# The ends of all stages of a four-layer graph network: barriers of semaphores alone, without GpSimd's DRAIN

## Chip, cores and metric

The kernel runs on one core of a Trainium2 chip. The metric is the device time of one execution in microseconds; the time of the kernel before is the median of three executions.

## What is computed

Four layers on a graph of 50000 nodes with 128 features (`x`) and 12500 edges (`src`, `dst`, edge features of 128, one edge weight). Each layer's output is added to its input and normalized over the features. The edges are few against the nodes, so most rows of a layer have no edge term.

```
x = layernorm(x + relu([x, sum_dst x[src], sum_dst edge_attr] @ W0.T + b0))            # layer 0
x = layernorm(x + gat(x))        # layer 1: attention over edges and self loops, batch norm, relu, + x
h = x @ W_neigh.T + b                                                                  # layer 2
s = (h + sum_dst([h[src], |h[dst] - h[src]|] @ W_edge.T + b)) / max(count, 1)
x = layernorm(x + [x, s] @ W_lin.T + b)
m = x[src] * edge_attr * mlp(weight) * cutoff(weight)                                  # layer 3
x = layernorm(x + softplus_shifted(prod_dst(m) @ W3 + b3))
```

## The kernel before, in words

The program is written engine by engine: each stage opens an `nc.Block()`, in which the five engines have an instruction stream each, and they wait for one another on semaphores. Node rows are worked in 98 groups of 512 rows, edges (sorted by their end on the chip) in 25 groups of up to 512, 98 tiles of 128 in all. A dense part runs over all nodes as if they had no edge; an "ends" part works out the rows of the nodes at which edges end, and writes them over the dense rows.

The stages follow one another in `program`, and each has its own buffers and semaphores. In order: `constants` (Block at line 250), `sort_edges` (337), the edge rows beside dense layer 0 (`run_stages`, 181), `layer0_ends` (1343), `attention` (1543), `batch_norm` (1757), `compose` beside dense layer 1 (181), `layer1_ends` (1830), `ahead` (gathers for layer 2) beside the last dense layer (181), `layer2_ends` (2009), and layer 3 beside the second half of its dense part (181). That makes 11 Blocks and, at 11 of the `with stage(nc)` ends, the clearing of the semaphores that the stage had used (the last Block is followed by two such ends, `constants` by none).

GpSimd issues the indirect DMAs, one per tile of 128 rows, whose descriptors are made in software: gathers by edge numbers in the first dense stage (lines 765, 776, 788), in `attention` (1556), `ahead` (1277) and layer 3 (2309), and scatters of finished rows in `layer0_ends` (1372), `layer1_ends` (1893), `layer2_ends` (2031) and layer 3 (2323). Where it scatters, its stream ends with waits for all scatters to have landed; where it only gathers, other engines wait for the data, and its stream ends behind the last issue. Sorting, `batch_norm` and `compose` have no DMA from GpSimd. SyncE issues all other loads and stores.

What stands at the end of a stage comes from two places. The end of a Block makes every engine drain and meet the others (the first barrier). Then `stage` clears its semaphores and has all engines meet again (the second barrier):

```python
        yield ctx, semaphore
        if used:
            nc.clear_and_free_semaphores(used)      # line 76
            nc.all_engine_barrier()                 # line 77
```

In the program that is built, a barrier is this: ACT, PE, DVE and SP each run a DRAIN that adds one to a semaphore "gather", and then wait for the semaphore "release"; GpSimd (POOL) runs a DRAIN, waits for "gather" to be 4, and adds 4 to "release". Line 76 is on GpSimd alone: a DRAIN that carries the range of semaphores to reset, and EVENT_SEMAPHORE_RANGE_CLEAR. In the rows, POOLq, SPq and so on are the sequencers of the engines, where DRAIN and EVENT_SEMAPHORE run; an engine's sequencer can be ahead of its engine.

Of the kernel before, what the change touches and what calls it, by code (L numbers as in the profile page):

```python
# [63 lines left out]
@contextmanager  # L64
def stage(nc):

    used = []

    def semaphore(name):
        used.append(nc.alloc_semaphore(name))  # L70
        return used[-1]

    with ExitStack() as ctx:
        yield ctx, semaphore
        if used:
            nc.clear_and_free_semaphores(used)
            nc.all_engine_barrier()


def rounds(engine, full, slots, body, tail=None):  # L80
# [40 lines left out]
def reused(g, slots=2):  # L121

    return not isinstance(g, int) or g >= slots
# [54 lines left out]
def run_stages(nc, sh, edge_stage=None, node_stage=None, unrolled=False, per_step=PER_STEP):  # L178


    with nc.Block() as block:
        def drive(engine, name):
            programs = [stage_[name](engine) if stage_ and name in stage_ else ([], None)
                        for stage_ in (edge_stage, node_stage)]
            (edge_parts, edge_end), (node_parts, node_end) = programs
            both_groups(engine, sh, edge_parts, node_parts, unrolled=unrolled or name == "gpsimd",
                        per_step=per_step)
            if edge_end:
                edge_end()
            if node_end:  # L190
                node_end()

        @block.sync
        def _(sp):
            drive(sp, "sync")

        @block.tensor
        def _(pe):
            drive(pe, "tensor")

        @block.scalar
        def _(act):
            drive(act, "scalar")

        @block.vector
        def _(dve):
            drive(dve, "vector")

        @block.gpsimd
        def _(pool):  # L210
            drive(pool, "gpsimd")
# [13 lines left out]
def constants(nc, ctx, semaphore, sh):  # L225

    c = {}

    def sb(name, shape, dt):
        c[name] = ctx.enter_context(nc.sbuf_tensor(name, shape, dt))  # L230
        return c[name]

    sb("iota_i", [128, 128], I32)
    sb("part_i", [128, 1], I32)
    sb("rank_i", [128, 128], I32)
    sb("iota", [128, 128], F32)
    sb("part", [128, 1], F32)
    sb("ident", [128, 128], F32)
    sb("to_next", [128, 128], F32)
    sb("to_last", [128, 128], F32)  # L240
    sb("onesb", [128, 128], BF16)
    sb("ones", [128, 128], F32)
    sb("zerosb", [128, 129], BF16)
    sb("ln_eps", [128, 1], F32)
    sb("ln_eps4", [128, 1], F32)
    sb("part_next", [128, 1], F32)
    sb("part_last", [128, 1], F32)
    iota_made = semaphore("iota_made")
    iota_cast = semaphore("iota_cast")
    with nc.Block() as block:  # L250
        @block.gpsimd
        def _(pool):
            pool.iota(c["iota_i"][:, :], pattern=[[1, 128]], base=0, channel_multiplier=0).then_inc(iota_made, 1)
            pool.iota(c["part_i"][:, :], pattern=[[0, 1]], base=0, channel_multiplier=1).then_inc(iota_made, 1)
            pool.iota(c["rank_i"][:, :], pattern=[[1, 128]], base=0, channel_multiplier=128).then_inc(iota_made, 1)

        @block.vector
        def _(dve):
            dve.wait_ge(iota_made, 3)
            dve.tensor_copy(c["iota"][:, :], c["iota_i"][:, :]).then_inc(iota_cast, 1)  # L260
            dve.tensor_copy(c["part"][:, :], c["part_i"][:, :]).then_inc(iota_cast, 1)
            dve.memset(c["onesb"][:, :], 1.0)
            dve.memset(c["ones"][:, :], 1.0)
            dve.memset(c["zerosb"][:, :], 0.0)
            dve.memset(c["ln_eps"][:, :], LN_EPS)
            dve.memset(c["ln_eps4"][:, :], LN_EPS / 4)
            dve.wait_ge(iota_cast, 2)
            row, col = c["iota"][:, 0:128], c["part"][:, 0:1]
            dve.tensor_scalar(c["part_next"][:, :], col, 1.0, None, ALU.add).then_inc(iota_cast, 1)
            dve.tensor_scalar(c["part_last"][:, :], col, -1.0, None, ALU.add).then_inc(iota_cast, 1)  # L270
            dve.tensor_scalar(c["ident"][:, :], row, col, None, ALU.is_equal)
            dve.wait_ge(iota_cast, 4)
            dve.tensor_scalar(c["to_next"][:, :], row, c["part_next"][:, 0:1], None, ALU.is_equal)
            dve.tensor_scalar(c["to_last"][:, :], row, c["part_last"][:, 0:1], None, ALU.is_equal)
    return c
# [8 lines left out]
def sort_edges(nc, c, sh, t, o_end, o_start, w):  # L284
# [6 lines left out]
    with stage(nc) as (ctx, semaphore):  # L291
# [42 lines left out]
                count, slot = count + 1, 1 - slot  # L334
            count, slot = count + 2 * min(k, 7), (slot + min(k, 7)) % 2

        with nc.Block() as block:
            @block.sync
            def _(sp):
                sp.wait_ge(filled, 2)  # L340
# [210 lines left out]
def flat(tile):  # L551
    return tile.rearrange("p a b -> p (a b)")
# [760 lines left out]
def layer0_ends(nc, c, sh, t, w, o, gram_ends):  # L1313


    with stage(nc) as (ctx, semaphore):
# [23 lines left out]
                             "issuing", "lone_made", "lone_u_made", "kept_inv_made", "shift_made",  # L1340
                             "lone_y_made", "ones_made", "gram_added", "gram_out"))

        with nc.Block() as block:
            @block.sync
            def _(sp):
                def load(g, k, r, tiles):
# [158 lines left out]
def attention(nc, c, sh, t, w, o, mixed_all, sums):  # L1505
# [4 lines left out]
    with stage(nc) as (ctx, semaphore):  # L1510
# [29 lines left out]
                 "both_made result_made last_made summed squared issuing finished")  # L1540
        S = {k: sem(k) for k in names.split()}

        with nc.Block() as block:
            @block.gpsimd
            def _(pool):
                last_node = pool.to_reg(sh["n"] - 1)
# [191 lines left out]
def batch_norm(nc, c, sh, w, gram_all, gram_ends, sums, out):  # L1738
# [3 lines left out]
    with stage(nc) as (ctx, semaphore):  # L1742
# [3 lines left out]
        def sem(name):  # L1746
            return semaphore("bn_" + name)
# [6 lines left out]
        a, b = (ctx.enter_context(nc.psum_tensor("bn_" + k, [128, 512], F32)) for k in ("a", "b"))  # L1754
        linked, gram_made, product, product_out, reduced, reduced_out, var_made, dev_made, columns, spread = (
            sem(k) for k in ("linked", "gram_made", "product", "product_out", "reduced", "reduced_out", "var_made", "dev_made", "columns", "spread"))
        with nc.Block() as block:
            @block.tensor
            def _(pe):
                pe.wait_ge(gram_made, 1)  # L1760
# [51 lines left out]
def layer1_ends(nc, c, sh, t, o, mixed, bn):  # L1812

    with stage(nc) as (ctx, semaphore):
# [3 lines left out]
        def sem(name):  # L1818
            return semaphore("e1_" + name)
# [7 lines left out]
        scattered = [sem("scattered0"), sem("scattered1")]  # L1827
        active_made, turn_made, u_made, y_made, issuing = (
            sem(k) for k in ("active_made", "turn_made", "u_made", "y_made", "issuing"))
        with nc.Block() as block:  # L1830
            @block.sync
            def _(sp):
                def load(g, s, r, tiles):
                    if reused(g):
                        sp.wait_ge(u_made, g - 1)
                    sp.dma_start(rows[:, s, 0:tiles, :], edge_rows(t["x1_ends"], g, tiles)).then_inc(rows_in[s], 16)
                edge_groups(sp, sh, (0, load))

            @block.scalar
            def _(act):  # L1840
                def activate(g, s, r, tiles):
                    n = tiles * 128
                    if reused(g):
                        act.wait_ge(turn_made, g - 1)
                    act.activation(active[:, s, 0:n], mixed[:, bass.ds(g * GE, n)], ACT.Relu,
                                   bias=bn["shift"][:, :], scale=bn["scale"][:, :]).then_inc(active_made, 1)
                act.preload_act_table_set(EXP_LN)
                edge_groups(act, sh, (0, activate), (1, lambda g, s, r, tiles: norm_inverse(norm, act, g, s, 128, tiles)))

            @block.tensor  # L1850
            def _(pe):
                def turn(g, s, r, tiles):
                    pe.wait_ge(active_made, g + 1)
                    if reused(g):
                        pe.wait_ge(u_made, g - 1)
                    for j in range(tiles):
                        last = pe.transpose(turned[s][:, j * 128:(j + 1) * 128], active[:, s, j * 128:(j + 1) * 128],
                                            c["ident"][:, :])
                    last.then_inc(turn_made, 1)
                edge_groups(pe, sh, (0, turn))  # L1860

            @block.vector
            def _(dve):
                def measure(g, s, r, tiles):
                    dve.wait_ge(turn_made, g + 1)
                    dve.wait_ge(rows_in[s], r * 16 + 16)
                    if reused(g):
                        dve.wait_ge(y_made, g - 1)
                    dve.tensor_tensor(flat(u[:, s, 0:tiles, :]), turned[s][:, 0:tiles * 128],
                                      flat(rows[:, s, 0:tiles, :]), ALU.add).then_inc(u_made, 1)  # L1870
                    dve.wait_ge(u_made, g + 1)
                    norm_measure(norm, dve, u[:, s, 0:tiles, :], g, s, 128, tiles)

                def scale(g, s, r, tiles):
                    if reused(g):
                        dve.wait_ge(scattered[s], r * 16 * GT)
                    norm_scale(norm, dve, y[:, s, 0:tiles, :], u[:, s, 0:tiles, :], g, s, 128, tiles).then_inc(y_made, 1)
                edge_groups(dve, sh, (0, measure), (1, scale))

            @block.gpsimd  # L1880
            def _(pool):
                scatter_rows(pool, sh, t["x2"], y, o["store_at"], y_made, issuing, scattered)
# [99 lines left out]
def layer2_ends(nc, c, sh, t, w, o, xa_t, xb_t):  # L1982

    with stage(nc) as (ctx, semaphore):
# [21 lines left out]
        def in_rows(bank, tiles):  # L2006
            return bank[:, 0:tiles * 128].rearrange("p (t f) -> p t f", f=D)

        with nc.Block() as block:
            @block.sync  # L2010
            def _(sp):
                def load(g, k, r, tiles):
# [529 lines left out]
```

## Time and profile before

| what | value |
|---|---|
| median of 3 runs | 2316.54 us (2311.86 to 2319.73) |
| the profiled execution | 2314.12 us, span of its instructions 2312.2 us |
| busy: PE, DVE, ACT, POOL | 1445.2, 1611.9, 1280.5, 1368.0 us |
| DMA | 369.61 MB, mean 160 GB/s |
| mean granted TensorE clock | 0.835 of full speed |
| ends of the stages (us) | 106.5, 511.2, 666.3, 1002.5, 1014.8, 1247.9, 1393.4, 1658, 1842.1, 2312.2 |

The busy times are sums over eleven stages with different limits; no engine is busy throughout. The instructions of a barrier are not counted as busy: they have rows of their own under the line of the `Block` or of the `stage` that made them, with the number of them, their shortest, median and longest time in ns, and the start of the first and the last. In rows of stretches each engine's busy time is followed by its number of instructions.

### The profile page before, as it was taken

The page shows a single profiled execution, that of the slowest core. Times are in us where ns is not written, and L with a number is a line of the kernel's source. Part 1 is how long each engine was busy: PE and PEld are TensorE (multiplying, and loading weights), DVE is VectorE, ACT ScalarE, POOL GpSimd, SP SyncE. Part 2 cuts the span into 40 slices and gives each one's busy share as a digit, 9 for nine tenths or more (in the row PEclk, how much of TensorE's full clock was granted, in tenths as well). Part 3 has the DMA queues.
Part 4 walks back from the last instruction along what each step waited for, and adds up shares of the span by engine and source line. Part 5 has one row for each costly group of instructions (what it writes and reads, how often), then busy time and mean ns, then how long its engine had stood idle before and what let it go on. Part 6 is the DMA issues. An engine that isn't in the chain of part 4 may idle for free. (4 is left out here: it accounts for less than half of the span.)

```text
span 2312.2 us, 35245 instructions
## 1 busy us (share of the span) xinstructions
PE 1445.2 (63%) x8142; PEld 1095.8 (47%) x8275; DVE 1611.9 (70%) x5772; ACT 1280.5 (55%) x4370; POOL 1368.0 (59%) x1376
## 2 busy tenths in 40 slices
PE   0299999978846566537774217787699436676300
PEld 0188888858822222236663106777456223344100
DVE  8578888868938999979997544555488448888400
ACT  0088888875534554539996216777422137777400
POOL 2577777746767787400001776777456577775276
PEclk9999999989967887759997558988899767777655
DMA  7278878866611111117774327877433168888211
GB/s 251 100 204 236 237 231 235 238 180 175 192 54 43 45 43 44 26 46 243 246 245 151 96 72 255 259 250 251 136 96 103 62 191 241 254 252 243 86 45 37
DMA packets 331158, 369.61 MB, mean 160 GB/s; under 512 B 39287, under 2 KB 224740, under 8 KB 330609
## 3 DMA queue, kind: packets, MB, share of 16 engines
q1 hardware_dynamic: 290224, 286.90, 39.9%
q0 software_dynamic: 40768, 80.87, 12.7%
q8 instruction: 59, 0.97, 0.2%
q14 instruction: 107, 0.87, 0.1%
HBM read 210.02 MB, written 160.50 MB: 160 GB/s over the span
## 5 line engine op out<-in xcount | busy, mean ns | idle before, releaser
L1893 POOL DMA_INDIRECT x<-e_y,by_end_store_at x98 | 96.5, 985 | 329.1 <-DVE e_y L686 301.4
L1064 ACT ACTIVATE d_y<-d_u,d_shift,d_norm_inv 128x128 f32<-128x128 f32 x586 | 243.9, 479 | 0.0
L662 DVE BATCH_NORM_STATS2 d_norm_stats<-d_u 128x6 f32<-128x128 f32 (+1 forms) x782 | 170.5, 281 | 6.8
L2031 POOL DMA_INDIRECT h<-e_y,by_start_store_at x98 | 101.8, 1039 | 81.1 <-issue 43.0
L1084 DVE SCALAR_TENSOR_TENSOR d_u<-d_summed,d_x 128x512 f32<-128x512 f32 x196 | 131.9, 673 | 23.0 <-PE d_summed L1030 13.8
L2309 POOL DMA_INDIRECT e_xa<-h,by_end_own_at x98 | 109.3, 1115 | 55.1 <-issue 35.2
L2323 POOL DMA_INDIRECT last<-e_y,e_store x98 | 96.4, 983 | 76.4 <-DMA last<-h_y 46.9
L1050 ACT ACTIVATE d_x_t<-d_turned 128x512 f32<-128x512 f32 x196 | 114.0, 581 | 49.8 <-PE d_turned L1018 49.6
L1556 POOL DMA_INDIRECT at_xa<-x,by_end_own_at x98 | 117.3, 1197 | 40.7 <-issue 29.2
L1372 POOL DMA_INDIRECT x<-e_y,by_end_store_at x98 | 97.1, 991 | 65.9 <-DVE e_y L686 35.1
L1556 POOL DMA_INDIRECT at_xb<-x,by_end_other_at x98 | 113.9, 1162 | 29.9 <-issue 29.9
L765 POOL DMA_INDIRECT p_ea<-edge_table,by_end_idx_at x98 | 100.3, 1024 | 48.0 <-issue 48.0
L1018 PE MATMUL d_turned<-ident,d_x 128*128 128x128 f32 (+1 forms) x782 | 120.1, 277 | 4.8 <-DMA d_x<-x 4.0
L1277 POOL DMA_INDIRECT ah_own<-x,by_start_own_at x98 | 97.7, 997 | 40.5 <-issue 29.6
L2194 PE MATMUL h_bank<-h_h,ident 128*128 128x512 f32 x196 | 117.8, 687 | 2.3 <-issue 2.2
L2309 POOL DMA_INDIRECT e_xb<-h,by_end_other_at x98 | 99.9, 1020 | 31.4 <-issue 30.8
L1226 DVE TENSOR_SCALAR d_y<-d_summed,d_inv 128x128 f32<-128x128 f32 x391 | 110.1, 344 | 9.9
L1030 PE MATMUL d_summed<-w_scaled,d_x_t 128*128 128x128 f32 (+1 forms) x782 | 105.1, 278 | 18.7 <-DVE d_u L1084 18.4
L788 POOL DMA_INDIRECT p_xs<-x,by_end_other_at x98 | 98.1, 1001 | 29.9 <-issue 29.5
L1182 PEld LDWEIGHTS d_summed<-w_wz,d_x_t 128*128 128x128 f32 (+1 forms) x782 | 113.3, 209 | 5.1
L776 POOL DMA_INDIRECT p_own<-x,by_end_own_at x98 | 97.9, 999 | 29.9 <-issue 29.6
L1277 POOL DMA_INDIRECT ah_other<-x,by_start_other_at x98 | 97.6, 996 | 29.9 <-issue 29.9
(446 smaller groups left out, 5159.8 us busy)
## 6 DMA issues: line engine op xcount, KB each, us to landing
d_x<-x SPq DMA_DIRECT2D x291, 256.0 KB
x<-d_y SPq DMA_DIRECT2D x194, 256.0 KB, 3.0
h<-d_y SPq DMA_DIRECT2D x97, 256.0 KB, 3.2
h_h<-h SPq DMA_DIRECT2D x97, 256.0 KB, 4.8
last<-h_y SPq DMA_DIRECT2D x97, 256.0 KB
edge_table<-so_table SPq DMA_DIRECT2D x2, 3234.0 KB
so_table<-edge_attr SPq DMA_DIRECT2D x2, 3136.0 KB
own_ends<-p_own SPq DMA_DIRECT2D x24, 256.0 KB, 2.9
```

The lines of the kernel that those rows point to most:

```text
L662: last = dve.bn_stats(nm["stats"][0:p, s, j, :], rows[:, j, :])
L1018: last = pe.transpose(bank[:, j * 128:j * 128 + p], x[0:p, k, j, :], c["ident"][0:p, 0:p])
L1030: last = pe.matmul(bank[0:p, j * 128:(j + 1) * 128], x_t[:, k % 2, j * 128:j * 128 + p], weight[:, :], start=False, stop=True, skip_group_ ...
L1050: act.activation(view(x_t[:, k % 2, :], p, t), view(turned[k % banks], p, t), ACT.Copy).then_inc(x_t_out, 1)
L1064: last = act.activation(y[0:p, s, j, 0:128], u[0:p, s, j, :], ACT.Identity, scale=norm["inv"][0:p, s, j:j + 1], bias=shift[0:p, s, j:j + 1])
L1084: dve.scalar_tensor_tensor(flat(u[0:p, k % 4, 0:t, :]), summed[k % banks][0:p, 0:t * 128], 0.0, flat(x[0:p, k, 0:t, :]), ALU.max, ALU.add) ...
L1182: last = pe.matmul(bank[0:p, j * 128:(j + 1) * 128], x_t[:, k % 2, j * 128:j * 128 + p], w["wz"][:, :], start=False, stop=True, skip_group ...
L1226: last = dve.tensor_scalar(y[0:p, k, j, :], summed[s][0:p, j * 128:(j + 1) * 128], inv[0:p, s, j:j + 1], None, ALU.mult)
L1277: pool.indirect_dma_start(out=to[:, k, j, :], out_offset=None, in_=t["x2"], in_offset=bass.IndirectOffsetOnAxis(ap=numbers[:, g * GT + j:g ...
L1556: pool.indirect_dma_start(out=to[:, k, j, :], out_offset=None, in_=t["x1"], in_offset=bass.IndirectOffsetOnAxis(ap=numbers[:, g * GT + j:g ...
L2194: pe.matmul(bank[0:p, 0:t * D], c["ident"][0:p, 0:p], flat(h[0:p, slot, 0:t, :]), start=False, stop=True, skip_group_check=True).then_inc( ...
L2309: pool.indirect_dma_start(out=to[:, k, j, :], out_offset=None, in_=t["h"], in_offset=bass.IndirectOffsetOnAxis(ap=numbers[:, g * GT + j:g ...
```

## The change

Every `nc.Block()` becomes `nc.Block(no_gpsimd_drain=True)`, eight places in the code that make the 11 Blocks, and the barrier at the end of `stage` becomes `nc.all_engine_barrier(sem_only=True)`. No computation, transfer or wait of the stages' own is touched: on every engine the instructions other than those of the barriers are the same in the same order.

```diff
@@ -74,7 +74,7 @@
         yield ctx, semaphore
         if used:
             nc.clear_and_free_semaphores(used)
-            nc.all_engine_barrier()
+            nc.all_engine_barrier(sem_only=True)
...
@@ -178,7 +178,7 @@
 def run_stages(nc, sh, edge_stage=None, node_stage=None, unrolled=False, per_step=PER_STEP):


-    with nc.Block() as block:
+    with nc.Block(no_gpsimd_drain=True) as block:
...
@@ -1340,7 +1340,7 @@
-        with nc.Block() as block:
+        with nc.Block(no_gpsimd_drain=True) as block:
             @block.sync
...
```

The other six places (lines 250, 337, 1543, 1757, 1830 and 2009) read like the last one. In the program that is built, GpSimd's stream at a stage end was, and is:

```
before                                     after
DRAIN                         (Block)
wait gather >= 4, subtract 4  (Block)      wait gather >= 4, subtract 4  (Block)
release + 4                   (Block)      release + 4                   (Block)
DRAIN, with reset range       (line 76)    DRAIN, with reset range       (line 76)
RANGE_CLEAR                   (line 76)    RANGE_CLEAR                   (line 76)
DRAIN                         (line 77)
wait gather >= 4, subtract 4  (line 77)    wait gather >= 4, subtract 4  (line 77)
release + 4                   (line 77)    release + 4                   (line 77)
```

On each of the other four engines the Block end was a DRAIN with "gather + 1" on it and a wait for "release"; now it is a DRAIN, a semaphore instruction with "gather + 1", and the wait. Line 77 was the same pair with a DRAIN, and now is two semaphore instructions without one. Over the whole program GpSimd's DRAINs go from 34 to 12, those of each other engine from 23 to 12, and each other engine has 22 semaphore instructions more.

## Rows read from the trace of the kernel before

**Rows 1.** The chain that ended last in order of time, around 1842 (start us, us)
```profile
1842.02 0.02 POOLq L77
```

**Rows 2.** Line 1343, Block of layer0_ends (count: ns min/median/max, first to last start us)
```profile
L1343 ACTq DRAIN  x1: 8/8/8, 656.0 to 656.0; - x1
...
L1343 POOLq DRAIN  x1: 8061/8061/8061, 657.4 to 657.4; - x1
L1343 SPq EVENT_SEMAPHORE  x1: 17/17/17, 665.7 to 665.7; - x1
```

**Rows 3.** Stretches: us, busy PE PEld DVE ACT POOL, PEclk, DMA share, GB/s
```profile
501.00:510.00 9.00, 2.60 (x11) 1.24 (x9) 5.64 (x14) 2.69 (x7) 0.00 (x0) 0.88 0.48 147
511.20:516.00 4.80, 1.41 (x5) 0.82 (x5) 0.07 (x1) 1.88 (x2) 0.00 (x0) 0.50 0.70 202
657.40:665.40 8.00, 0.00 (x0) 0.00 (x0) 0.00 (x0) 0.00 (x0) 0.00 (x0) 0.50 0.00 0
966.00:1001.70 35.70, 9.64 (x21) 4.78 (x19) 32.32 (x59) 17.73 (x43) 0.00 (x0) 0.59 0.00 0
1653.20:1657.20 4.00, 0.00 (x0) 0.00 (x0) 0.00 (x0) 0.00 (x0) 0.00 (x0) 0.50 0.00 0
```

**Rows 4.** Line 1830, Block of layer1_ends
```profile
L1830 DVEq DRAIN  x1: 643/643/643, 1376.9 to 1376.9; - x1
...
L1830 POOLq DRAIN  x1: 8052/8052/8052, 1384.7 to 1384.7; - x1
```

**Rows 5.** Line 2009, Block of layer2_ends
```profile
L2009 POOLq DRAIN  x1: 8052/8052/8052, 1833.3 to 1833.3; - x1
```

**Rows 6.** Line 181, Block of run_stages, window 2295 to 2313
```profile
L181 POOLq DRAIN  x1: 9037/9037/9037, 2301.7 to 2301.7; - x1
```

**Rows 7.** Line 181, Block of run_stages, window 480 to 514
```profile
L181 POOLq DRAIN  x1: 13058/13058/13058, 487.8 to 487.8; - x1
...
L181 SPq DRAIN  x1: 7/7/7, 510.1 to 510.1; - x1
```

**Rows 8.** Line 1543, Block of attention
```profile
L1543 POOLq DRAIN  x1: 25670/25670/25670, 940.4 to 940.4; - x1
...
L1543 DVEq DRAIN  x1: 237/237/237, 1001.4 to 1001.4; - x1
```

**Rows 9.** Line 181, Block of run_stages, window 1394 to 2000
```profile
L181 POOLq DRAIN  x1: 23830/23830/23830, 1633.4 to 1633.4; - x1
...
L181 DVEq DRAIN  x1: 458/458/458, 1652.7 to 1652.7; - x1
```

**Rows 10.** Timeline of POOL, last DMA of five blocks: start us, us, instruction [idle before]
```profile
492.14 1.00 POOL L788 DMA_INDIRECT p_xs<-x,by_end_other_at  x1 [0.30 <-issue]
...
655.09 0.98 POOL L1372 DMA_INDIRECT x<-e_y,by_end_store_at  x1 [0.30 <-DMA x<-e_y,by_end_store_at]
...
956.81 0.99 POOL L1556 DMA_INDIRECT at_xb<-x,by_end_other_at  x1 [0.31 <-issue]
...
1648.00 1.00 POOL L1277 DMA_INDIRECT ah_other<-x,by_start_other_at  x1 [0.30 <-issue]
...
1830.89 0.98 POOL L2031 DMA_INDIRECT h<-e_y,by_start_store_at  x1 [0.30 <-DMA h<-e_y,by_start_store_at]
```

**Rows 11.** Line 76, clearing of a stage's semaphores, whole span
```profile
L76 POOLq DRAIN  x11: 60/103/173, 106.0 to 2311.8; - x11
L76 POOLq EVENT_SEMAPHORE_RANGE_CLEAR  x11: 45/200/460, 106.1 to 2311.9; - x11
```

**Rows 12.** Line 77, barrier of a stage's end, whole span
```profile
L77 POOLq DRAIN  x11: 34/34/46, 106.3 to 2312.0; - x11
```

**Rows 13.** Lines 337, 1757, 181 (1000 to 1400): Blocks of sorting, batch_norm, compose
```profile
L337 POOLq DRAIN  x1: 41/41/41, 89.3 to 89.3; - x1
...
L1757 POOLq DRAIN  x1: 40/40/40, 1002.5 to 1002.5; - x1
...
L181 POOLq DRAIN  x1: 34/34/34, 1014.9 to 1014.9; - x1
```

More of the change, by code:

```diff
@@ L335, in sort_edges @@
             count, slot = count + 2 * min(k, 7), (slot + min(k, 7)) % 2
-        with nc.Block() as block:
+        with nc.Block(no_gpsimd_drain=True) as block:
             @block.sync
@@ L1341, in layer0_ends @@
                              "lone_y_made", "ones_made", "gram_added", "gram_out"))
-        with nc.Block() as block:
+        with nc.Block(no_gpsimd_drain=True) as block:
             @block.sync
@@ L1541, in attention @@
         S = {k: sem(k) for k in names.split()}
-        with nc.Block() as block:
+        with nc.Block(no_gpsimd_drain=True) as block:
             @block.gpsimd
@@ L1756, in batch_norm @@
             sem(k) for k in ("linked", "gram_made", "product", "product_out", "reduced", "reduced_out", "var_made", "dev_made", "columns", "spread"))
-        with nc.Block() as block:
+        with nc.Block(no_gpsimd_drain=True) as block:
             @block.tensor
@@ L1829, in layer1_ends @@
             sem(k) for k in ("active_made", "turn_made", "u_made", "y_made", "issuing"))
-        with nc.Block() as block:
+        with nc.Block(no_gpsimd_drain=True) as block:
             @block.sync
@@ L2007, in in_rows @@
             return bank[:, 0:tiles * 128].rearrange("p (t f) -> p t f", f=D)
-        with nc.Block() as block:
+        with nc.Block(no_gpsimd_drain=True) as block:
             @block.sync
```

## The prediction

> **What bounds the kernel now.** The chain of waits reaches back only to the barrier of line 77 at 1842 us, in front of the last stage [rows 1]. Such a barrier stands in front of every stage, so what a stage end costs is read at that stage end. I listed the sequencers' own instructions at each of the eleven `Block` ends (the lines of `nc.Block`) and at the eleven stage ends (lines 76 and 77). There the reader should see two things: which engine comes last to the barrier, and how long GpSimd's DRAIN is.
>
> At the end of `layer0_ends` the other engines are in by 656.0 us, GpSimd's last scatter has landed by 657.4, and then GpSimd drains for 8061 ns before the barrier opens at 665.7 [rows 2]. In that stretch no engine and no DMA queue does anything: the row for 657.40 to 665.40 has zeros in every column [rows 3]. So these 8 us are not a wait for data. The end of `layer1_ends` reads the same, VectorE through its drain at 1377.5 and GpSimd draining from 1384.7 for 8052 ns [rows 4], that of `layer2_ends` with 8052 ns [rows 5], and the last one with 9037 ns [rows 6]. These four drains are on the path.
>
> At three other ends GpSimd drains too, but under other work. In the first dense stage the row is 13058 ns from 487.8, over at 500.9, while SP comes to the barrier only at 510.1 [rows 7]. In `attention` it is 25670 ns from 940.4, over at 966.1, while VectorE works until 1001.4 and is through its own drain at 1001.6 [rows 8]. In the last dense stage it is 23830 ns from 1633.4, over at 1657.2; VectorE, the last of the others, is through its drain at 1652.7 + 0.46 = 1653.2 [rows 9], and the four microseconds after that are empty again [rows 3]. These long rows contain GpSimd's last gathers, since the sequencer runs ahead of them: the last gathers start at 492.14, 956.81 and 1648.00 and take 1 us [rows 10]. From their ends, 493.1, 957.8 and 1649.0, to the end of the drain are 7.7, 8.3 and 8.2 us. So the drain itself is **about 8 us in all seven ends at which GpSimd issued DMAs**, whether it begins right behind a gather or after all scatters have landed. Where GpSimd issued none since the last barrier, its drain is 41, 40 and 34 ns [rows 13], and a second drain behind the first is 34 to 46 ns [rows 12].
>
> **The change part by part.** It takes 22 of GpSimd's 34 DRAINs away (11 at the Block ends, 11 at line 77) and 11 of the 23 on each other engine (line 77). The other engines keep their drain at the Block end, and put one more semaphore instruction behind it. One GpSimd DRAIN per stage end is not removed: that of line 76, which stands ahead of the clearing of the semaphores, between the two barriers.
>
> *The eight-microsecond drain.* What the line-76 DRAIN costs when it is the first one behind DMAs is a row that the trace does not have: before, it always stood behind the Block-end DRAIN, and it takes 60 to 173 ns [rows 11]. That is the lower bound. The upper bound is the longest first drain that started with all DMAs landed, 9037 ns [rows 6]. I take 8.05 us, the value of two of the three inner ends with nothing else running [rows 4, 5], because the cost went with being first behind DMAs at every end, and not with the place: the next nearest rows, a second drain, show only that there was nothing left to do.
>
> Then the position decides. Line 76 stands behind the first barrier, so its drain starts only when **all** engines have come, and all engines wait at the second barrier for it: it can no longer lie under other work.
>
> - First dense stage: others last at 510.1. The drain was over 9 us before; now 8.05 us are added. **+8.05.**
> - `attention`: others last at 1001.6, drain over at 966.1; the cover is gone. **+8.05.**
> - Last dense stage: the drain now starts at 1653.2 and ends at 1661.3, where it ended at 1657.2. **+4.0.**
> - `layer0_ends`, `layer1_ends`, `layer2_ends` and the last stage: GpSimd comes last in all four, so the same 8.06, 8.05, 8.05 and 9.04 us begin a few tenths later and end the barrier as before. **0.**
> - Sorting, `batch_norm` and the compose stage: GpSimd issued no DMA, its drains are 34 to 41 ns [rows 13]. **0.**
> - Small things: at each of eleven ends GpSimd has one 34 to 46 ns drain and the gap around it less [rows 12], about 0.1 us; the drains of the other engines at line 77 lie under GpSimd's clearing, which takes 45 to 460 ns [rows 11]. The extra semaphore instruction on the engine that comes last costs 17 ns. **-1.0** in all; if the gaps stay, 0.
>
> What follows a delayed barrier starts as late as the barrier: every engine is held there, so no queue or prefetch takes the 8 us up. [...] Sum: 8.05 + 8.05 + 4.0 - 1.0 = **+19.1 us**. With 7.72 or 9.04 us as the drain (the shortest and the longest above) the sum is 18.1 to 23.1.
>
> The profiled execution took 2314.12 us (span 2312.2), the median of the three runs is 2316.54, from 2311.86 to 2319.73. On the profiled one the sum gives 2333.2; against the median, which I forecast, **2335.6 us**.
>
> [...]
>
> **The rivals.** *Faster: the line-76 drain does no such work.* It carries a range of semaphores to reset, and takes longer than a plain second drain (60 to 173 against 34 to 46 ns [rows 11, 12]), so it may do other work than the plain drain, and stay there. Then the four drains on the path are gone, 8.06 + 8.05 + 8.05 + 9.04 = 33.2, the last dense stage ends 4.0 earlier, and 1.0 of small things: -38.2, **2278 us**. It decides by one price: with p us for the line-76 drain at each of the seven ends, all of them exposed, the change is 7p - 38.2, so the sign turns at p = 5.5 us. For it: the name of the operation is shared, the work need not be. Against: every row agrees with "first drain behind DMAs pays".
>
> *No change: the 8 us run by themselves.* If GpSimd cleans up for 8 us from its last DMA on, whether a drain is issued or not, a drain after a late barrier finds it done: the hidden three cost nothing, the four on the path stay. -1.0 us, **2315.5**. For it: the ends 7.7 to 8.3 us behind the last gather. Against: at `layer0_ends` and `layer2_ends` the last scatter is issued by 656.07 and 1831.87 [rows 10], the drain starts 1.3 and 1.4 us after that, and still takes 8061 and 8052 ns; a clean-up on its own clock would have been shorter by that much.
>
> *Much slower: the whole row is the drain.* If 13.06, 25.67 and 23.83 us were the drain's own cost, the sum would be 13.06 + 25.67 + 19.8 = +58.5, **2375**. The gathers seen inside these rows [rows 10] speak against it.
>
> **How the numbers follow.** Forecast (moved and uncovered) 0.70; faster 0.18; no change 0.11; much slower 0.01. About 0.3% or 7 us is what a measurement of this kernel can tell from no change, so the three chances are these, with 0.71 for slower. The range: the forecast case by its bounds is 2314.1 + 18.1 = 2332 to 2316.5 + 23.1 = 2340, and with the scatter of the runs (-4.7, +3.2) 2328 to 2343; to reach 8 in 10 it must take in the no-change case, 2315.5 less 4.7, so 2311. The faster case stays outside. The forecast's own range is 2328 to 2343.
>
> **What would show it.** In the changed profile: no GpSimd DRAIN at the Block lines or line 77, eleven at line 76, seven of them near 8 us and four short; the barrier of `attention` open to all engines some 8 us after VectorE's arrival, that of the first dense stage 8 us after SP's, and zeros for all engines and DMA in those stretches; `layer1_ends` from its first instruction to its end as long as before. Line-76 drains all under 0.2 us would make the forecast wrong towards 2278; long ones only at the four ends where GpSimd comes last would make it wrong towards 2315.

## The result, and the profile after

The changed kernel takes 2274.2 us (median of 4 runs, 2272.75 to 2276.31) against 2314.81 for the kernel before (median of 4): a ratio of 0.9823, 95% interval 0.9803 to 0.9843, so 40.6 us less. The forecast was 2335.6 us and slower. The time lies near the 2278 us of the first rival, "the line-76 drain does no such work", to which I had given 0.18.

The page of the changed kernel, its span, busy times, granted clock and DMA share:

```profile
span 2271.0 us, 35267 instructions
...
PE 1441.7 (63%) x8142; PEld 1093.2 (48%) x8275; DVE 1610.4 (71%) x5772; ACT 1278.8 (56%) x4370; POOL 1363.2 (60%) x1376
...
PEclk9999999999977888769998558998799867778655
DMA  7278888766621111116775327777533268888311
```

The work is the same (before: 1445.2, 1611.9, 1280.5 and 1368.0 us on PE, DVE, ACT and POOL); the span is 41.2 us shorter. Now the two lines of the stage end, over the whole span:

```profile
L76 POOLq DRAIN  x11: 55/94/156, 105.2 to 2270.6; - x11
L76 POOLq EVENT_SEMAPHORE_RANGE_CLEAR  x11: 45/202/460, 105.4 to 2270.7; - x11
...
L77 POOLq EVENT_SEMAPHORE  x22: 17/17/17, 105.6 to 2270.9; - x22
```

These answer to [rows 11, 12]. Line 76 has eleven of the twelve GpSimd DRAINs that are left (the other stands at the program's start, 174 ns). It is now the first one behind all DMAs of a stage, and its longest of eleven is 156 ns. It does not do the 8 us of work.

What a barrier is made of is in the rows too. Line 77 before:

```profile
L77 POOLq EVENT_SEMAPHORE  x22: 17/17/17, 106.4 to 2312.1; - x22
L77 SPq DRAIN  x11: 7/7/7, 106.1 to 2311.9; - x11
L77 ACTq DRAIN  x11: 8/14/127, 106.1 to 2311.9; - x11
L77 DVEq DRAIN  x11: 10/19/128, 106.1 to 2311.9; - x11
L77 PEldq DRAIN  x11: 8/13/13, 106.1 to 2311.9; - x11
...
L77 SPq EVENT_SEMAPHORE  x11: 17/17/17, 106.5 to 2312.2; - x11
```

and the end of the Block at line 1343 in the changed kernel:

```profile
L1343 DVEq EVENT_SEMAPHORE  x2: 21/21/21, 649.9 to 656.1; - x2
L1343 SPq EVENT_SEMAPHORE  x2: 17/17/17, 651.5 to 656.0; - x2
...
L1343 DVEq DRAIN  x1: 194/194/194, 649.7 to 649.7; - x1
...
L1343 SPq DRAIN  x1: 7/7/7, 651.5 to 651.5; - x1
```

The trace has two semaphores on these instructions, 96 ("gather") and 97 ("release"). Before, 96 is raised on the DRAIN of each of the four other engines; in the changed kernel that DRAIN carries no semaphore, and the first of two EVENT_SEMAPHOREs behind it raises 96 (VectorE: DRAIN at 649.66, EVENT_SEMAPHORE at 649.90). GpSimd's first EVENT_SEMAPHORE, at 655.93, waits for 96 and lowers it, its second, at 656.01, raises 97, and the four other engines' last, which wait for 97, start at 656.05 to 656.06. Over the whole trace GpSimd has 34 DRAINs before and 12 after, each other engine 23 and 12; the EVENT_SEMAPHOREs go from 1095 to 1117 on ScalarE, 1718 to 1740 on VectorE, 1099 to 1121 on TensorE and 270 to 292 on SyncE, and stay at 402 on GpSimd.

The ends themselves, at `layer0_ends`, `layer1_ends`, `layer2_ends`, `attention` and the last dense stage (line 181, from 1600 to 1655 us). Where another engine is among the last to come, its drain is shown too; for each the barrier opens with GpSimd's second EVENT_SEMAPHORE:

```profile
L1343 POOLq EVENT_SEMAPHORE  x2: 17/17/17, 655.9 to 656.0; - x2
...
L1343 ACTq DRAIN  x1: 14/14/14, 654.5 to 654.5; - x1
...
L1830 POOLq EVENT_SEMAPHORE  x2: 17/17/17, 1373.9 to 1373.9; - x2
...
L1830 DVEq DRAIN  x1: 641/641/641, 1366.1 to 1366.1; - x1
...
L2009 POOLq EVENT_SEMAPHORE  x2: 17/17/17, 1812.3 to 1812.4; - x2
...
L1543 POOLq EVENT_SEMAPHORE  x2: 17/17/17, 991.8 to 991.9; - x2
...
L1543 DVEq DRAIN  x1: 246/246/246, 991.5 to 991.5; - x1
...
L181 POOLq EVENT_SEMAPHORE  x2: 17/17/17, 1634.5 to 1634.6; - x2
...
L181 DVEq DRAIN  x1: 458/458/458, 1634.0 to 1634.0; - x1
```

And the timeline of GpSimd around the first of them, the last scatter of `layer0_ends` and the first gather of `attention`:

```profile
653.57 0.98 POOL L1372 DMA_INDIRECT x<-e_y,by_end_store_at  x1 [0.30 <-DMA x<-e_y,by_end_store_at]
657.51 1.05 POOL L1556 DMA_INDIRECT at_xa<-x,by_end_own_at  x1 [2.96 <-SPq L1543]
```

GpSimd's row of the last scatter ends at 654.55 (653.57 + 0.98), the barrier opens at 656.0, the next stage's first gather starts at 657.51. Before, the same two starts were at 655.09 [rows 10] and 667.23, the second behind the barrier that the drain of [rows 2] held back to 665.7. At the last dense stage VectorE's drain ends at 1634.5 and the barrier opens at 1634.6; before, it had to wait 4 us for GpSimd [rows 9].

The lengths of the stages, from the barrier of one to that of the next (line 77), before and after, in us:

| stage | before | after | difference | GpSimd's Block-end drain on the path before |
|---|---|---|---|---|
| sorting, and edge rows beside dense layer 0 | 511.2 | 510.6 | -0.6 | none |
| `layer0_ends` | 155.1 | 146.0 | -9.1 | 8.06 |
| `attention`, `batch_norm` | 348.5 | 348.1 | -0.4 | none |
| `compose` beside dense layer 1 | 233.1 | 231.9 | -1.2 | none |
| `layer1_ends` | 145.5 | 137.8 | -7.7 | 8.05 |
| `ahead` beside the last dense layer | 264.6 | 260.8 | -3.8 | 4.0 |
| `layer2_ends` | 184.1 | 177.7 | -6.4 | 8.05 |
| layer 3, and the end | 470.1 | 458.0 | -12.1 | 9.04 |
| sum | 2312.2 | 2270.9 | -41.3 | 37.2 |

Of the 41.3 us, 39.1 went out of the five stages where the drain was on the path. The two ends at which it lay wholly under other work, those of the first dense stage and of `attention`, give next to nothing, neither gain nor loss. What is left beside the 37.2 us is of both signs. In `layer2_ends` 1.7 us less than the drain went, in the last stage 3 us more; there the gathers run closer together, 98 pairs from 1813.8 to 2094.6 us where they took from 1843.0 to 2126.6, 2.8 us longer. Part of this is how far kernels without the drain differ among themselves: in the kernel with the pairs of drains below, which has no plain GpSimd drain in these two stages, `layer2_ends` took 176.0 us and the last stage 459.5. No run isolates a cause.

### The profile page after: what moved, and what is told of

The parts are those of the page before. It is cut to its first block and busy times, and to the rows that moved or that the text cites. A ratio compares the mean times of both kernels' runs of the same rounds, so it can differ in the third digit from the quotient of the medians.

```text
span 2271.0 us, 35267 instructions
## 1 busy us (share of the span) xinstructions
PE 1441.7 (63%) x8142; PEld 1093.2 (48%) x8275; DVE 1610.4 (71%) x5772; ACT 1278.8 (56%) x4370; POOL 1363.2 (60%) x1376
## 5 line engine op out<-in xcount | busy, mean ns | idle before, releaser
L1556 POOL DMA_INDIRECT at_xa<-x,by_end_own_at x98 | 112.7, 1150 | 32.5 <-issue 29.2
```

Source lines behind the costliest of these rows:

```text
L1556: pool.indirect_dma_start(out=to[:, k, j, :], out_offset=None, in_=t["x1"], in_offset=bass.IndirectOffsetOnAxis(ap=numbers[:, g * GT + j:g ...
```

## The experiments

The question was why the drain of line 76 is short. The edits below are shown against the changed kernel, and each ratio is to the kernel before, run again beside them (median of 13 runs, 2316.74 us). Kernels with probes inside the stages ran once; of them the rows are read, and not the time. Theory A: the kind of DRAIN decides, a plain one works off what GpSimd's DMAs left, one with a reset range does not. Theory B: the place decides, and whatever drain stands behind the meeting of all engines finds nothing left to do (this takes in the rival that the work runs by itself).

**Only the Blocks changed.**

```diff
-            nc.all_engine_barrier(sem_only=True)
+            nc.all_engine_barrier()
```

> The Blocks keep the change (no GpSimd DRAIN at their ends); the barrier of line 77 gets its plain drains back, so that GpSimd runs a DRAIN with a reset range (line 76), the clearing, and then a plain DRAIN. Theory A (the kind decides: a plain DRAIN that is first behind GpSimd's DMAs works for 8 us, one with a reset range does not, and leaves the work standing): the line-77 DRAIN is about 8 us at the seven ends with DMAs, all of them exposed, 2274.2 + 7 x 8.05 + 1 = 2331 us. Theory A' (kind decides, but the reset range settles the account too) and theory B (the place decides: any drain behind the meeting of all engines finds nothing left): line 77 stays at 34 to 46 ns, 2275 us.

Measured (4 runs): 2274.35 us against 2316.74, ratio 0.9817 (0.9801 to 0.9834). GpSimd's drains in it, line 76 and line 77:

```profile
L76 POOLq DRAIN  x11: 55/94/156, 105.3 to 2271.5; - x11
...
L77 POOLq DRAIN  x11: 34/40/46, 105.6 to 2271.6; - x11
```

The Block flag alone gives the whole gain. The plain drain that follows line 76 finds nothing to do. Either something in line 76 had settled the account of GpSimd's DMAs, that is, what the next plain drain would have worked for (theory A'), or behind the meeting of all engines there was nothing to settle (theory B). Theory A with the work left standing is out; A' and B are not told apart.

**Only line 77 changed**, the Blocks as before.

```diff
-    with nc.Block(no_gpsimd_drain=True) as block:
+    with nc.Block() as block:
```

(and so at all eight places, which are then as in the kernel before)

> The other part alone: the Blocks drain as in the kernel before, only the barrier of line 77 is without drains. All theories: GpSimd's Block-end drains stay at 8 us and more, line 76 at 60 to 173 ns; the gain is what I called small things, 1.0 us: 2313.8 us.

Measured (10 runs): 2313.75 us against 2316.74, ratio 0.9991 (0.9981 to 1.0001), which is no change that can be told. The Block-end drains of `layer0_ends`, `layer1_ends` and `layer2_ends` are back:

```profile
L1343 POOLq DRAIN  x1: 8051/8051/8051, 656.9 to 656.9; - x1
...
L1830 POOLq DRAIN  x1: 8052/8052/8052, 1384.1 to 1384.1; - x1
...
L2009 POOLq DRAIN  x1: 8042/8042/8042, 1835.3 to 1835.3; - x1
```

**A plain drain in the place of line 76.**

```diff
         if used:
+            nc.gpsimd.drain()
             nc.clear_and_free_semaphores(used)
             nc.all_engine_barrier(sem_only=True)
```

> The changed kernel with one plain GpSimd DRAIN right ahead of line 76, between the two barriers: the place of the line-76 DRAIN, the kind of the removed one. Theory A (kind): about 8 us at each of the seven ends with DMAs, exposed, 34 to 46 ns at the others: 2274.2 + 7 x 8.05 + 0.5 = 2331 us. Theory B (place): 34 to 46 ns at all, 2275 us.

Measured (4 runs): 2332.72 us against 2316.74, ratio 1.0066 (1.0049 to 1.0083); its profiled span is 2331.4 us. Here the added drain is line 76 and the one with the range line 77. Line 76 over the whole span, then alone at the ends of the first dense stage, of `attention` and of the last dense stage, and then line 77:

```profile
L76 POOLq DRAIN  x11: 46/8048/9032, 105.5 to 2331.0; - x11
...
L76 POOLq DRAIN  x1: 7732/7732/7732, 510.2 to 510.2; - x1
...
L76 POOLq DRAIN  x1: 8216/8216/8216, 1009.9 to 1009.9; - x1
...
L76 POOLq DRAIN  x1: 8226/8226/8226, 1669.4 to 1669.4; - x1
...
L77 POOLq DRAIN  x11: 55/103/167, 105.6 to 2331.1; - x11
```

The same place, another kind, and the 8 us are there, also at the three ends where they had been hidden wholly or in part. In their stretches nothing else runs (columns as in [rows 3]):

```profile
510.20:517.90 7.70, 0.00 (x0) 0.00 (x0) 0.00 (x0) 0.00 (x0) 0.00 (x0) 0.50 0.00 0
1010.00:1018.00 8.00, 0.00 (x0) 0.00 (x0) 0.00 (x0) 0.00 (x0) 0.00 (x0) 0.50 0.00 0
1669.50:1677.50 8.00, 0.00 (x0) 0.00 (x0) 0.00 (x0) 0.00 (x0) 0.00 (x0) 0.50 0.00 0
```

Theory B is out. The last gather of `attention` in this run:

```profile
962.66 1.00 POOL L1557 DMA_INDIRECT at_xb<-x,by_end_other_at  x1 [0.31 <-issue]
```

The plain drain starts at 1009.9, 46 us after this gather was issued (962.66 + 1.00), and still takes 8216 ns: the work does not run by itself. This kernel is what I had taken the change to be. Its profiled span is 19.2 us above that of the kernel before, where my sum said 19.1, and its median 16.0 us above. By the barriers of line 78, which was line 77, the three uncovered ends make their stages 7.6, 9.7 and 4.2 us longer, 21.5 in all, and the other stages are 2.3 us shorter.

**Probes.** Pairs of plain drains in the changed kernel.

```diff
         for j in range(tiles):
             pool.indirect_dma_start(
...
+        if g in (0, 1, 2, 12):
+            pool.drain()
+            pool.drain()
...
+            @block.gpsimd
+            def _(pool):
+                pool.drain()
+                pool.drain()
```

The second piece is in the Block of `batch_norm`.

> The changed kernel with pairs of plain GpSimd DRAINs put in as probes: behind the first, second, third and thirteenth group of four scatters in layer1_ends, and in batch_norm, where GpSimd has had no DMA for 35 us. Theory A with a fixed price: 8 us in the first of each pair, for 4, 36 or 196 DMAs since the last drain alike, and in batch_norm too; 34 to 46 ns in the second of each. If the price goes with the number of DMAs: below 1 us for the groups of four. If the work runs by itself after the last DMA: batch_norm 34 to 46 ns.

Measured (one run): 2283.44 us. The first probe of `layer1_ends` and the one behind it, the first of the pair at the thirteenth group, and the one in `batch_norm`:

```profile
L1903 POOLq DRAIN  x1: 5261/5261/5261, 1247.8 to 1247.8; - x1
...
L1904 POOLq DRAIN  x1: 46/46/46, 1253.0 to 1253.0; - x1
...
L1903 POOLq DRAIN  x1: 9035/9035/9035, 1314.7 to 1314.7; - x1
...
L1760 POOLq DRAIN  x1: 48/48/48, 992.9 to 992.9; - x1
```

and GpSimd's last DMA before the first and before the third of these rows:

```profile
1250.45 0.98 POOL L1898 DMA_INDIRECT x<-e_y,by_end_store_at  x1 [0.31 <-issue]
...
1318.81 0.98 POOL L1898 DMA_INDIRECT x<-e_y,by_end_store_at  x1 [0.30 <-issue]
```

The price is not fixed: the row of 5261 ns holds GpSimd's rows of three scatters (1247.85 to 1251.43), and the drain ends 1.6 us after the last of them (1251.43 to 1253.0). The second and third pairs, again behind four scatters, have rows of 5066 and 5102 ns that end 1.4 and 1.5 us behind the last scatter. With 40 DMAs since the drain before, it ends 3.9 us behind (1319.79 to 1323.7). The groups of four are not below the 1 us that I expected for a price by number, but no row here tells whether a wait for the scatters to land is in these times. In `batch_norm` the probe takes 48 ns, against my 8 us: it starts at 992.9, and the DRAIN of line 76 at the end of `attention` at 992.3, so the account was settled there. By the run before (46 us, and 8216 ns) it was not time that had settled it.

**The price by the number of DMAs.** A plain drain behind a wait for all scatters so far, so that their landing is not in its row.

```diff
+        if g in (0, 2, 6, 14):
+            for k in range(min(g + 1, 2)):
+                pool.wait_ge(scattered[k], 16 * GT * len(range(k, g + 1, 2)))
+            pool.drain()
```

The like stands at the end of `layer0_ends`, `layer1_ends` and `layer2_ends`, in the middle of `layer2_ends`, and twice in layer 3, there the first without a wait for landing.

> The changed kernel with plain GpSimd DRAINs as probes, each behind the wait for all scatters so far, at different numbers of DMAs since the last drain or reset: in layer1_ends 4, 8, 16, 32 and 38, in layer2_ends 64 and 34, in layer0_ends 98; in layer 3 196 gathers without a wait for landing, then 98 scatters. Theory P (the drain goes through what GpSimd's DMAs have left, at about 0.07 to 0.08 us each, up to some limit): 0.3, 0.6, 1.2, 2.5, 3.0, 5.0, 2.7 and 8 us; the 196 gathers 8 us behind the last issue (the limit), the last 98 again 8 to 9. Theory F (8 us whatever the number; then the pairs of the run before, 1.5 us behind the last issue at groups of four, stay unexplained): 8 us in each.

Measured (one run): 2317.67 us. The rows in this order: 4, 8, 16, 32 and 38 scatters since the last settling, then 64, 34 and 98; then behind the 196 gathers of layer 3 without a wait, and its 98 scatters:

```profile
L1901 POOLq DRAIN  x1: 382/382/382, 1263.1 to 1263.1; - x1
...
L1901 POOLq DRAIN  x1: 697/697/697, 1275.8 to 1275.8; - x1
...
L1901 POOLq DRAIN  x1: 1344/1344/1344, 1299.3 to 1299.3; - x1
...
L1901 POOLq DRAIN  x1: 2651/2651/2651, 1344.4 to 1344.4; - x1
...
L1905 POOLq DRAIN  x1: 3141/3141/3141, 1397.7 to 1397.7; - x1
...
L2044 POOLq DRAIN  x1: 5272/5272/5272, 1791.6 to 1791.6; - x1
...
L2048 POOLq DRAIN  x1: 2820/2820/2820, 1845.7 to 1845.7; - x1
...
L1379 POOLq DRAIN  x1: 8064/8064/8064, 656.2 to 656.2; - x1
...
L2327 POOLq DRAIN  x1: 11974/11974/11974, 2129.9 to 2129.9; - x1
...
L2339 POOLq DRAIN  x1: 8047/8047/8047, 2306.4 to 2306.4; - x1
```

From 4 to 98 DMAs the drain takes 382, 697, 1344, 2651, 2820 (34), 3141 (38), 5272 and 8064 ns: **about 82 ns for each scatter of 128 rows**, from (8064 - 382) / 94, with next to nothing fixed (382 - 4 x 82 = 54 ns). Theory P holds for 4 to 98 scatters, F is out. For 196 and 294 DMAs the price is hardly higher than for 98: the row of 11974 ns ends at 2141.9, and the last gather is this one,

```profile
2132.70 1.00 POOL L2320 DMA_INDIRECT e_xb<-h,by_end_other_at  x1 [0.31 <-issue]
```

so it ends 8.2 us behind 196 gathers, as the rows of the kernel before were 7.7 (294), 8.3 (196) and 8.2 (196) behind theirs. These are all gathers, and no run has fewer gathers or more scatters: whether the growth stops at a number of DMAs, the limit of theory P, or a gather costs less than a scatter, is not shown. Why the last stage's was 9.04 us for 196 gathers and 98 scatters stays open too; with a drain between the two it is 8047 ns.

**Which instruction settles.** Line 76 is a DRAIN with a range and a clearing.

```diff
+                pool.drain(semaphore_range=range(min(q.num for q in scattered), max(q.num for q in scattered) + 1))
+                pool.drain()
...
+    pool.sem_clear(spare)
+    pool.drain()
...
+                pool.drain(semaphore_range=range(spare.num, spare.num + 1))
+                pool.drain()
```

The pieces stand at the ends of GpSimd's programs of `layer0_ends`, `layer1_ends` and `layer2_ends`; `spare` is a semaphore that nothing uses.

> Which of the two instructions of line 76 settles the account of GpSimd's DMAs: the changed kernel with, behind the waits for the last scatters, in layer0_ends a DRAIN with the range of the scatters' own semaphores and then a plain DRAIN; in layer1_ends a clearing of one unused semaphore and then a plain DRAIN; in layer2_ends a DRAIN with the range of one unused semaphore and then a plain DRAIN. If the DRAIN with a range settles everything: plain 34 to 48 ns in layer0_ends and layer2_ends, 8.05 us in layer1_ends. If it settles its own range alone: layer2_ends 8.05 us too. If the clearing settles it: layer1_ends short, layer0_ends and layer2_ends 8.05 us.

Measured (one run): 2279.15 us. The six instructions in their order:

```profile
L1379 POOLq DRAIN  x1: 55/55/55, 655.3 to 655.3; - x1
...
L1380 POOLq DRAIN  x1: 48/48/48, 655.3 to 655.3; - x1
...
L1903 POOLq EVENT_SEMAPHORE_RANGE_CLEAR  x1: 44/44/44, 1372.1 to 1372.1; - x1
...
L1904 POOLq DRAIN  x1: 8064/8064/8064, 1372.2 to 1372.2; - x1
...
L2044 POOLq DRAIN  x1: 59/59/59, 1816.5 to 1816.5; - x1
...
L2045 POOLq DRAIN  x1: 46/46/46, 1816.6 to 1816.6; - x1
```

A DRAIN with a range takes 55 to 59 ns and leaves nothing for the plain drain behind it, whether the range holds the scatters' own semaphores or one that no DMA uses. The clearing settles nothing: the plain drain behind it takes 8064 ns. So in line 76 it is the DRAIN with the range that settles, all at once and without the 82 ns each.

## Why the prediction was wrong

- **The step that failed** is the price of the line-76 drain. I bounded it by 60 to 173 ns below and 9.04 us above, and took 8.05, "because the cost went with being first behind DMAs at every end, and not with the place". It measured 55 to 156 ns at eleven ends, the lower bound. In the trace of before, every expensive drain was plain and first, and every one with a range stood second, so the rows could not separate the kind from the order. I read the common name DRAIN as a common price. The experiment with a plain drain in that place shows that order and place were read rightly and the kind was not.
- With that price the sum was the one of the first rival: 33.2 on the path, 4.0 in the last dense stage, 1.0 of small things, 38.2 in all; measured 40.6 between the medians and 41.2 between the spans. Its sign point, 5.5 us for the drain, lies far above what line 76 takes. (The formula beside it, 7p - 38.2, has one price at all seven ends, and gives +18.2 for 8.05 where my sum, with the four ends on the path at their own lengths, gives +19.1; the sign does not hang on this.)
- **The drains on the path** were right: 8.06, 8.05, 8.05 and 9.04 us are gone where they were said to be, and 4.0 us in the last dense stage (-3.8 measured).
- **The uncovering** was right as a mechanism: put a drain that costs 8 us behind the first barrier, and the three hidden ones come out, +16.0 us between medians and +19.2 between two single profiled executions, against 19.1. That the spans meet the sum to 0.1 us is chance: the three terms were 8.05, 8.05 and 4.0 and measured 7.6, 9.7 and 4.2.
- **The price as fixed** ("about 8 us in all seven ends") was right only for these numbers of DMAs. It is 82 ns a scatter from 4 to 98 of them, and no stage in which GpSimd issues DMAs has fewer than 98.
- **No change by itself** was rightly held unlikely: 46 us after the last gather the drain still takes 8.2 us. The account is settled by an instruction, not by time.
- **Rows of one name, DRAIN, are of many lengths**: at line 77 before, the medians of the four other engines are 7 to 19 ns, GpSimd took 34 to 46 ns, and a plain drain of GpSimd behind DMAs goes from 382 ns at 4 of them to 8064 ns at 98.
- **Small things** of line 77 gave -3.0 us, not to be told from none, where 1.0 was expected.

## What to carry to other kernels

Where a barrier ends a stage in which GpSimd issued DMAs, look for its DRAIN in the sequencer's rows: it is not in the busy times (GpSimd's 1368.0 us before and 1363.2 after), and in this kernel up to 9 us of an empty machine hid behind it (zeros for every engine and the DMAs from 2301.7 to 2310.7 before). In this kernel, from which it was taken out, each transfer that matters has its own wait on a semaphore, as the scatters do, and a DRAIN with a reset range still follows before the semaphores are cleared. No run here tries it without these two. And when a row's price is carried over to an instruction of the same name in another place, ask whether any row has that form in that position; if none has, the two bounds are two cases with their chances, not one price.

## What the runs showed of the hardware

- A plain DRAIN of GpSimd works about 82 ns for each of its scatters of 128 rows since the last settling (382 ns for 4, 2651 for 32, 8064 for 98), when all of them have landed; at the stage ends no engine and no DMA queue does anything meanwhile (zeros from 657.40 to 665.40 [rows 3], and with a plain drain at line 76 from 510.2 to 517.9, 1010 to 1018 and 1669.5 to 1677.5). For 196 gathers it is 8.2 us (8216 and 8226 ns), for 294 gathers 7.7 (7732 ns), for 196 gathers and 98 scatters 9.0.
- A DRAIN with a reset range settles the same account in 55 to 59 ns, for both ranges that were tried, and in 55 to 156 ns at line 76. These runs show nothing that a stage loses by it: the stages behind take no longer than before.
- The account does not settle with time: 46 us after the last gather the plain drain still takes 8216 ns.
- A drain's row can be much longer than its work, since GpSimd's sequencer runs ahead: 25670 ns in `attention`, from 940.4 [rows 8], with the last gather only at 956.81, so that 8.3 us of it came behind the end of that gather [rows 10].
